# Expert tiles of a two-layer GNN and MoE kernel: later token transposes, the fetch and the gate moved, fewer pads awaited, and fillers on TensorE

## The chip, the cores and the metric

The kernel runs on one core of one Trainium2 chip. The metric is device time in microseconds (us) of one execution. The engines are TensorE (PE, its weight loads PEld), VectorE (DVE), ScalarE (ACT), GpSimd (POOL) and SyncE (SP); each takes its instructions in program order, and they wait for one another by semaphores. ACT, SP and POOL also issue DMAs, each on its own queue.

## The reference

x has 2048 rows (tokens) of 256, adj is 2048 x 2048. Everything is float32.

```python
x = x + gnn0(LN(x), adj)      # two graph convolutions with D^-1/2 adj D^-1/2, relu between
x = x + ffn0(LN(x))           # 16 experts, the 2 best of a softmax, H = 1024
x = x + gnn1(LN(x), adj)      # relu(A_norm @ H_in @ W), A = adj + I
x = x + ffn1(LN(x))           # 8 experts, the 2 best, renormalized

# ffn0, in full
probs = softmax(x @ Wg + bg); topk_vals, topk_idx = top_k(probs, 2)
h = relu(einsum('bsd,edh->ebsh', x, W1) + b1)
ex = einsum('ebsh,ehd->ebsd', h, W2) + b2
out = einsum('bse,ebsd->bsd', sparse, ex) + x
out = (out - mu) * rsqrt(var + 1e-5) * gamma + beta
# ffn1: gelu in place of relu, no LN at the end
```

## The kernel before

**Stages.** `gnn12()` computes the first graph convolution and half of the second; `rows(0)` ends it row tile by row tile, normalizes the rows, computes gates and the place of each token in its expert's list, and POOL writes each normalized row with its gates and its number (288 wide) twice into `xs_d`, sorted by expert. `experts(0)` runs the experts over tiles of 128 such rows. `combine()` normalizes the sum of their outputs, adds it to R (the residual), normalizes again, multiplies by the third graph weight (Wg3) and begins the product with the adjacency matrix. `rows(1)` and `experts(1)` follow as in layer 0.

**Precision.** Matrix products are split: an operand is a rounded high part (hi) and the rest (lo), and three matmuls hi·hi, lo·hi, hi·lo stand for one. So each operand passes twice: ACT writes the hi part, DVE (for w2, POOL) the lo part.

**An expert tile.** Layer 0 has 40 tiles, layer 1 has 36. Tile t goes through the engines like this, every engine in the order given:

- ACT: the activation of the two halves of h (hrow, L914); x_hi(t+1) (L895) from the transposed tokens in PSUM; the side copy (L897: gates and token numbers of the tile, 32 columns); fetch(t+3) (L878 to L881: a table load, register work, the DMA of the token tile xg); a look into the table; if tile t is the first of its expert, w1hi of the next expert (L885, two passes); hThi (L929, two passes); weigh(t−1) (L902: y times gate); if it opens an expert, w2hi.
- DVE: h plus bias (L1374) twice; x_lo(t+1) (L1351); in an opening tile w1lo (L1345, two passes); add_b2(t−1) (L1359); hTlo (L1388) twice.
- PE: the token transposes x_t(t+2) (L1709), down(t−1) (L1728 to L1730, 24 matmuls), the transposes of h (L1717, 8), up(t+1) (L1701 to L1703, 12 matmuls).
- POOL: in an opening tile w2lo (L569); the copy of the token numbers (L557); the scatter with addition of y(t−1) (L561), which is issued only when the scatter before it has landed.
- SP: `load(e, slot)` (L354 to L358) brings the raw weights and the biases of expert e as soon as the buffers are free.

An expert's weights are thus split during the first tile of the expert before it. Token tiles have two buffers, and so have y, the split weights and the transposed tokens in PSUM.

**Starts of the expert stages.** SP writes one tile of dummy rows behind each expert's list, the pads: 16 in layer 0, 8 in layer 1 (L364 to L366), and only then loads the weights of experts 1 to 3. ACT issues the DMA of xg for tile 0 behind the scatters of the rows and the first pad (L948), then waits for all pads, then fetches tile 1 and does x_hi(0).

**combine().** DVE adds beta to R in one instruction (L1244) and then takes five groups of row tiles (2, 2, 4, 4, 4) through statistics (`stat`), a power of the variance on POOL (L450), the shift −mean·rstd (L1225), ACT's normalization, gamma and addition; the same statistics again on the sum, and ACT's xn (L752) = rstd·R + shift. PE transposes xn (`turn`, L1607) and multiplies by Wg3 (`project`, L1617), ACT and DVE write the hi and lo parts of the result, scaled by dis (D^-1/2).

## Time and profile before

| what | us |
|---|---|
| median of 3 timed runs (1113.06 to 1117.82) | 1113.5 |
| the profiled execution, its own time | 1115.57 |
| its span in the trace | 1113.9 |
| PE busy, share of the span | 939.4, 84% |
| DVE busy | 619.0, 56% |
| ACT busy | 522.0, 47% |
| POOL busy | 387.4, 35% |
| expert tiles of layer 0, 304.62 to 632.20 | 327.58 |
| expert tiles of layer 1, 832.88 to 1100.00 | 267.12 |

The two expert stages take over half of the span. The profile's window table gives each engine's busy time in a stretch and the clock that TensorE was granted there, as a share of the full 2.4 GHz. The list of waits groups the idle time ahead of an engine's instructions by what ended it; "issue" stands where the trace shows nothing that did. In a timeline, a row is an instruction or a run of like ones, and a bracket at its end is the engine's idle time before it. The rows that the prediction uses follow the change.

### The profile page before, as it was taken

To read this page: it belongs to the slowest core of one execution; us is meant where nothing else is said; L and a number is where in the kernel's file an instruction comes from. 1 tells how busy PE (TensorE), PEld (TensorE's weight loads), DVE (VectorE), ACT (ScalarE), POOL (GpSimd) and SP (SyncE) were. 2 spreads that over 40 slices of the span, in tenths; PEclk is the share of its full clock that TensorE was granted. 3 is DMA by queue.
4 is the path that set the end of the run, shared out by engine and by line. 5 is a ranking of instruction groups with operands and counts; after the bars stand their busy time and mean duration, and the time that the engine had idled before them with its cause. 6 is when DMAs were issued, how large, how long until landed. Compare 5 with 4: busy or idle time off the path is not lost.

```text
span 1113.9 us, 22822 instructions
## 1 busy us (share of the span) xinstructions
PE 939.4 (84%) x6022; PEld 833.0 (75%) x6023; DVE 619.0 (56%) x1348; ACT 522.0 (47%) x952; POOL 387.4 (35%) x360
## 2 busy tenths in 40 slices
PE   7899999996389879998998646899748999999995
PEld 6557789985278768887877535899728898898884
DVE  7744566787165544545545456578736555545442
ACT  5243444442165645556545235454416545545541
POOL 3010002365035444444344321336623343234321
PEclk9999999998599988998998968999959999999998
DMA  9800012223655665646456291512365445344221
GB/s 369 335 0 1 20 57 87 70 74 112 217 149 178 211 191 179 184 134 187 104 165 208 29 371 82 193 51 79 103 209 167 109 129 139 78 95 134 40 36 25
DMA packets 82893, 147.67 MB, mean 133 GB/s; under 512 B 7696, under 2 KB 66448, under 8 KB 78736
## 3 DMA queue, kind: packets, MB, share of 16 engines
q1 hardware_dynamic: 57008, 115.42, 29.4%
q0 software_dynamic: 14016, 19.41, 9.2%
q10 hardware_dynamic: 11808, 12.10, 3.7%
q8 instruction: 30, 0.49, 0.2%
q14 instruction: 31, 0.25, 0.1%
HBM read 119.21 MB, written 27.69 MB: 132 GB/s over the span
## 4 chain that ended last, share of the span: by engine, by line
PE 54%; DVE 15%; issue 8%; ACT 8%; DMA 5%; POOL 3%; ACTq 3%; SPq 2%; DVEq 1%; POOLq 0%
PE PS L1728 6%; PE PS L1730 5%; PE PS L1729 5%; PE PS L1701 5%; PE PS L1703 5%; PE PS L1702 5%; PE PS L1717 4%; PE PS L1467 3%; DMA xg<-xs_d 3%; DVE hTlo L1388 2%; PE PS L1520 2%; PE PS L1525 2%; POOL powers L450 2%; PE PS L1521 2%; PE PS L1481 2%
## 5 line engine op out<-in xcount | busy, mean ns | idle before, releaser
L1728 PE MATMUL PS<-w2hi,hThi 128*128 (+1 forms) x608 | 186.9, 307 | 34.5 <-DVE hTlo L1388 33.6
L1730 PE MATMUL PS<-w2hi,hTlo 128*128 (+1 forms) x608 | 180.6, 297 | 0.0
L1729 PE MATMUL PS<-w2lo,hThi 128*128 (+1 forms) x608 | 180.4, 297 | 0.0
L1728 PEld LDWEIGHTS PS<-w2hi,hThi 128*128 128x128 f32 x608 | 125.0, 206 | 41.0 <-issue 40.7
L914 ACT ACTIVATE hrow<-hrow 128x512 f32<-128x512 f32 x152 | 93.0, 628 | 123.7 <-DVE hrow L1374 123.3
L1701 PE MATMUL PS<-w1hi,xThi 128*128 (+1 forms) x312 | 131.9, 423 | 18.9 <-DVE xTlo L1351 14.6
L1520 PE MATMUL PS<-Xhi,Uhi 128*128 128x256 f32 x512 | 130.1, 292 | 11.7 <-ACT Uhi L671 7.8
L1374 DVE TENSOR_TENSOR hrow<-PS,b_bc 128x512 f32<-128x512 f32 x152 | 101.4, 687 | 63.0 <-PE PS L1703 43.1
L1044 DVE TENSOR_TENSOR Ulo<-AT,Uhi 128x1024 fp32r<-128x1024 f32 x86 | 105.0, 1227 | 53.6 <-ACT Uhi L671 53.2
L569 POOL TENSOR_TENSOR w2lo<-raw,w2hi 128x1024 f32 (+1 forms) x44 | 113.1, 2790 | 49.3 <-issue 49.3
L929 ACT ACTIVATE hThi<-PS 128x512 fp32r<-128x512 f32 x152 | 82.1, 592 | 97.8 <-PE PS L1717 97.8
L1729 PEld LDWEIGHTS PS<-w2lo,hThi 128*128 128x128 f32 x608 | 125.2, 206 | 0.0
L1521 PE MATMUL PS<-Xlo,Uhi 128*128 128x256 f32 x512 | 125.2, 283 | 0.0
L1730 PEld LDWEIGHTS PS<-w2hi,hTlo 128*128 128x128 f32 x608 | 125.1, 206 | 0.0
L1703 PE MATMUL PS<-w1hi,xTlo 128*128 (+1 forms) x312 | 125.1, 401 | 0.0
L1702 PE MATMUL PS<-w1lo,xThi 128*128 (+1 forms) x312 | 124.1, 398 | 0.0
L1388 DVE TENSOR_TENSOR hTlo<-PS,hThi 128x512 fp32r<-128x512 f32 x152 | 97.7, 684 | 20.4 <-ACT hThi L929 20.0
L1520 PEld LDWEIGHTS PS<-Xhi,Uhi 128*128 128x128 f32 x512 | 97.6, 191 | 14.8 <-issue 9.9
L450 POOL TENSOR_TENSOR powers<-to_pow,half 128x1 f32<-128x1 f32 (+2 forms) x46 | 52.6, 1144 | 145.4 <-DVE to_pow L1077 93.5
L671 ACT ACTIVATE Uhi<-AT 128x1024 fp32r<-128x1024 f32 x86 | 88.8, 1049 | 22.0 <-PE PS L1482 14.0
L1521 PEld LDWEIGHTS PS<-Xlo,Uhi 128*128 128x128 f32 x512 | 97.8, 191 | 0.1
L561 POOL DMA_INDIRECT acc_d<-y_sb,idx_use x40 | 65.4, 1634 | 88.5 <-ACT y_sb L902 71.8
(190 smaller groups left out, 1730.7 us busy)
## 6 DMA issues: line engine op xcount, KB each, us to landing
raw<-in_L_ffn_W_dram SPq DMA_DIRECT2D x48, 1024.0 KB, 5.2
AT<-in_adj_dram SPq DMA_DIRECT2D x32, 1024.0 KB, 14.6
b_bc<-in_L_ffn_b_dram SPq DMA_DIRECT2D x24, 512.0 KB, 5.6
xg<-xs_d ACTq DMA_DIRECT2D x82, 144.0 KB, 2.6
R<-in_x_dram SPq DMA_DIRECT2D x8, 512.0 KB, 4.6
xs_d<-dummy SPq DMA_DIRECT2D x26, 144.0 KB, 1.8
b_bc<-in_L_ffn_b_dram SPq DMA_DIRECT2D x24, 128.0 KB, 5.6
out_dram<-R SPq DMA_DIRECT2D x16, 128.0 KB, 1.7
```

Source lines behind the costliest of these rows:

```text
L569: pool.tensor_tensor(w2lo[:, slot_w, 4 * q:4 * q + 4, :].rearrange("p a c d -> p (a c) d"), raw2[:, 4 * q:4 * q + 4, :], w2hi[:, slot_w, 4 ...
L1044: dve.tensor_tensor(unit_dst(Ulo[n % 2][:], n), unit_src(n), unit_dst(Uhi[n % 2][:].bitcast(F32), n), ALU.subtract).then_inc(S("alo"), 1)
L1374: dve.tensor_tensor(hrow[:, b * BANK:(b + 1) * BANK], PS[:, H_PS[b], :], bias, ALU.add).then_inc(S(f"h_biased{l}"), 1)
L1388: dve.tensor_tensor(hTlo[:, b * HCB:(b + 1) * HCB, :], PS[:, HT_PS[b], :].rearrange("p (c t) -> p c t", c=HCB), hThi[:, b * HCB:(b + 1) * ...
L1520: pe.matmul(PS[:, o_bank(l, m), 0:D], hi, Xhi[:, j, :], start=(j == 0), stop=False)
L1521: ins = pe.matmul(PS[:, o_bank(l, m), 0:D], hi, Xlo[:, j, :], start=False, stop=False)
L1701: pe.matmul(PS[:, H_PS[b], :], xThi[:, k, :], hi, start=(k == 0), stop=False)
L1702: pe.matmul(PS[:, H_PS[b], :], xThi[:, k, :], lo, start=False, stop=False)
L1703: ins = pe.matmul(PS[:, H_PS[b], :], xTlo[:, k, :], hi, start=False, stop=(k == KD - 1))
L1728: pe.matmul(yp, hThi[:, k, :], hi, start=(k == 0), stop=False)
L1729: pe.matmul(yp, hThi[:, k, :], lo, start=False, stop=False)
L1730: ins = pe.matmul(yp, hTlo[:, k, :], hi, start=False, stop=(k == HC - 1))
```

## The change

- **x_t one tile later.** PE transposes the tokens of tile t+1, not t+2, at the start of tile t; the extra x_t(0, 1) ahead of the first tile goes.
- **fetch behind the hThi passes.** ACT issues fetch(t+3) behind hThi. In the first tile it waits there for the pads that are left.
- **Side copy on DVE**, behind x_lo.
- **Gate as scale of the relu, layer 0 alone.** DVE copies the gate of the tile's expert into gate_col, a column per tile, ahead of the h biases; ACT's relu takes it as its scale; add_b2 becomes b2·gate + y in one instruction and is the last step ahead of the scatter. Layer 1 keeps weigh.
- **Pads.** SP loads expert 1 ahead of the pads. ACT waits for the first four pads ahead of fetch(0, 1) and x_hi(0), and for the rest in the first tile.
- **POOL.** The row scatters wait for one semaphore (gates) where they waited for three. Behind the issue of the last y scatter POOL signals `scattered`, for which DVE's addition of beta waits.
- **Centred rows in combine.** xn is R − mean; its shift is written with the statistics. rstd goes into dsr = dis·rstd (`scale3`), the scale of the hi and lo parts behind project.
- **Fillers on PE.** 12 transposes behind the matmul of the totals and 30 behind those of the tables, in both layers, and 5 matmuls of 512 columns in combine ahead of turn(0), all into PSUM areas that are overwritten later.

```diff
@@ sync, expert_loads
+                load(1, 1)
                 sp.wait_ge(S("pads"), l + 1)
                 for e in range(E):
...
-                    sp.dma_start(xs_d[l][ds(row, P), :], dummy[:]).then_inc(S(f"pad_first{l}" if e == 0 else f"pad_rest{l}"), 16)
-                for e in range(1, 4):
+                    sp.dma_start(xs_d[l][ds(row, P), :], dummy[:]).then_inc(S(f"pad_first{l}" if e == 0 else f"pad_next{l}" if e < 4 else f"pad_rest{l}"), 16)
+                for e in range(2, 4):
                     load(e, e)
@@ gpsimd
-                pool.wait_ge(S("slots"), NBT * l + b + 1)
                 pool.wait_ge(S("gates"), NBT * l + b + 1)
-                pool.wait_ge(S("xn_r"), NT * l + n + 1)
...
                 scatter(pair, 1)
+                pool.sem_inc(S("scattered"), 1)
@@ scalar, combine
-                        ins = act.activation(xn3[:, T % UB, :], R[:, T, :], ACT.Identity, bias=nshift[:, T:T + 1],
-                                             scale=rstd[:, T:T + 1])
+                        ins = act.activation(xn3[:, T % UB, :], R[:, T, :], ACT.Identity, bias=nshift[:, T:T + 1])
...
+                    act.wait_ge(S("scale3"), g + 1)
...
-                                       scale=dis[:, 1, T:T + 1]).then_inc(S("s3_hi"), 1)
+                                       scale=dsr[:, T:T + 1]).then_inc(S("s3_hi"), 1)
@@ scalar, experts
-                    act.activation(side[:, ds((t % XB) * SIDE, SIDE)], xg[odd][:, D:RW], ACT.Copy).then_inc(S(f"side{l}"), 1)
...
                         act.activation(hrow[:, b * BANK:(b + 1) * BANK], hrow[:, b * BANK:(b + 1) * BANK],
-                                       func).then_inc(S(f"h_act{l}"), 1)
+                                       func, scale=gate_col[:, odd:odd + 1] if l == 0 else 1.0).then_inc(S(f"h_act{l}"), 1)
                     x_hi(t + 1, 1 - odd)
-                    fetch(*tile_at(pair, odd, 3))
...
                     if first:
+                        act.wait_ge(S(f"pad_rest{l}"), 16 * (E - 4))
+                    fetch(*tile_at(pair, odd, 3))
+                    if first:
                         for q in range(2):
                             split2_dyn(0, q)
                     else:
-                        weigh(*tile_at(pair, odd, -1), e_before)
+                        if l == 1:
+                            weigh(*tile_at(pair, odd, -1), e_before)
...
-                act.wait_ge(S(f"pad_rest{l}"), 16 * (E - 1))
+                act.wait_ge(S(f"pad_next{l}"), 16 * 3)
@@ vector, combine
                     dve.tensor_scalar(vare[:, tiles], mv[:, tiles, 1], LN_EPS, None, ALU.add).then_inc(S("cmb_vare"), 1)
+                    if src is R:
+                        dve.tensor_scalar(nshift[:, tiles], mv[:, tiles, 0], -1.0, None, ALU.mult).then_inc(S("x_shift3"), 1)
...
+                def scale3(g, n):
+                    tiles = slice(*GROUPS[g])
+                    dve.wait_ge(S("cmb_rstd"), n)
+                    dve.tensor_tensor(dsr[:, tiles], dis[:, 1, tiles], rstd[:, tiles], ALU.mult).then_inc(S("scale3"), 1)
...
                 dve.wait_ge(S("gb_in"), 48)
+                dve.wait_ge(S("scattered"), 1)
...
-                shift_c(0, 3, "x_shift3")
+                scale3(0, 3)
@@ vector, experts
+                    dve.tensor_copy(side[:, ds((t % XB) * SIDE, SIDE)], xg[odd][:, D:RW]).then_inc(S(f"side{l}"), 1)
...
+                    b2 = b2_bc[:, ds(e % 4, 1), :].rearrange("p a d -> p (a d)")
+                    if l == 0:
+                        dve.wait_ge(S("gate_col"), t + 1)
+                        dve.scalar_tensor_tensor(y_sb[odd][:], b2, gate_col[:, odd:odd + 1], PS[:, Y_PS, 0:D],
+                                                 ALU.mult, ALU.add).then_inc(S(f"y_ready{l}"), 1)
...
+                    if l == 0:
+                        dve.wait_ge(S(f"side{l}"), t + 1)
+                        if not (first or second):
+                            dve.wait_ge(S(f"y_ready{l}"), t - 1)
+                        dve.tensor_copy(gate_col[:, odd:odd + 1], side[:, ds((t % XB) * SIDE + GATE - D + e, 1)]).then_inc(S("gate_col"), 1)
@@ tensor
+                for n in range(12):
+                    pe.transpose(PS[:, XT0_PS[0], 0:P], ident, ident)
                 pe.wait_ge(S("tval"), l + 1)
...
+                for n in range(30):
+                    pe.transpose(PS[:, XT0_PS[0], 0:P], ident, ident)
...
                 pe.wait_ge(S("gb_in"), 48)
+                pe.wait_ge(S("cmb_vare"), 1)
+                for n in range(5):
+                    pe.matmul(PS[:, P3_PS[1], :], ident, Wg3[:].rearrange("p k d -> p (k d)"), start=True, stop=True)
                 turn(0)
...
-                    x_t(pair + 1, odd)
+                    x_t(*tile_at(pair, odd, 1))
...
-                x_t(0, 1)
                 tile(0, 0, first=True)
```

On ACT, in an expert tile of layer 0 from behind x_hi on, the side copy, the fetch (L878 to L881) and the W1 passes, which a tile runs only if it opens an expert, stand like this before (hThi follows):

```order
L897 ACTIVATE side<-xg_131 128x32
L878 TENSOR_LOAD table
L878 ISA x2
L881 ISA
L881 DMA xg_131<-xs_d 128x288
L924 REGISTER_ALU
L924 COMPARE_AND_BRANCH
L884 ISA
L885 ISA
L885 ACTIVATE w1hi<-raw_120 128x1024
```

and, at the same place, now (x_hi is L897 here, and nothing stands between it and the first of these rows):

```order
L924 COMPARE_AND_BRANCH
L886 ISA
L887 ISA
L887 ACTIVATE w1hi<-raw_122 128x1024
L887 ISA
L887 ACTIVATE w1hi<-raw_122 128x1024
L924 UNCONDITIONAL_BRANCH
L929 ACTIVATE hThi<-PS 128x512 x2
L880 TENSOR_LOAD table
L880 ISA x2
L883 ISA
L883 DMA xg_133<-xs_d 128x288
```

The side copy has left the engine, and the five rows of the fetch stand behind the two hThi passes.

On PE, at the start of the expert stage of layer 0, where up(0) ends and tile 0 begins, before:

```order
L1703 MATMUL PS<-w1hi_122,xTlo_135 128x512
L1709 MATMUL PS<-ident_50,xg1_132 128x128 x2
L269 TENSOR_LOAD table_88
L269 ISA x2
L1709 MATMUL PS<-ident_50,xg0_131 128x128 x2
L1717 MATMUL PS<-ident_50,hrow_130 128x128 x8
```

and now:

```order
L1734 MATMUL PS<-w1hi_124,xTlo_137 128x512
L271 TENSOR_LOAD table_89
L271 ISA x2
L1740 MATMUL PS<-ident_50,xg1_134 128x128 x2
L1748 MATMUL PS<-ident_50,hrow_132 128x128 x8
```

Tile 0 now holds the transposes of tile 1 (xg1), and those of tile 2 (xg0) have moved into the next tile.

On SP, between the biases of expert 0 and the first pad, before:

```order
L361 DMA b_bc<-in_L_ffn_b_dram 128x1024
L362 DMA b_bc<-in_L_ffn_b_dram 128x256
L365 TENSOR_LOAD pad_row
L365 ISA x2
L366 ISA
L366 DMA xs_d<-dummy 128x288
```

and now:

```order
L363 DMA b_bc<-in_L_ffn_b_dram 128x1024
L364 DMA b_bc<-in_L_ffn_b_dram 128x256
L356 DMA raw_122<-in_L_ffn_W_dram 128x2x1024
L357 DMA b_bc<-in_L_ffn_b_dram 128x1024
L359 DMA raw_123<-in_L_ffn_W_dram 128x8x256
L360 DMA b_bc<-in_L_ffn_b_dram 128x256
L368 TENSOR_LOAD pad_row
L368 ISA x2
L369 ISA
L369 DMA xs_d<-dummy 128x288
```

The four DMAs of expert 1's weights and biases stand ahead of the first pad.

## Rows read from the trace of the kernel before

**Rows 1.** windows: us, then engines' busy time, granted clock, DMA share, GB/s
```profile
304.62:632.20 327.58, 292.72 (x1840) 262.63 (x1838) 167.90 (x267) 179.17 (x338) 141.64 (x109) 0.94 0.55 163
...
832.88:1100.00 267.12, 249.95 (x1656) 226.50 (x1654) 137.88 (x227) 136.85 (x277) 94.91 (x84) 0.98 0.39 100
```

**Rows 2.** timeline of PE: start us, us, instruction; a smooth tile
```profile
320.85 1.04 PE L1717 MATMUL PS<-ident,hrow 128*128 128x128 f32 x8
...
327.59 1.04 PE L1717 MATMUL PS<-ident,hrow 128*128 128x128 f32 x8
```

**Rows 3.** PE's waits, whole span: us in total, times, longest us
```profile
PE PS L1728 <- DVE hTlo L1388: 33.6, 20, 2.5
...
PE PS L1709 <- DMA xg<-xs_d: 21.7, 12, 6.1
...
PE PS L1709 <- issue: 5.1, 5, 1.6
...
PE PS L1701 <- DVE w1lo L1345: 4.0, 1, 4.0
```

**Rows 4.** timeline, an opening tile of layer 0; brackets: idle before, releaser
```profile
451.50 0.36 ACT L895 ACTIVATE xThi<-PS 128x256 fp32r<-128x256 f32 x1
...
452.15 0.34 ACTq L881 DMA_DIRECT2D xg<-xs_d  x1
...
453.57 2.01 ACT L885 ACTIVATE w1hi<-raw 128x1024 f32 x2 [1.59 <-issue]
...
454.84 2.36 DVE L1345 TENSOR_TENSOR w1lo<-raw,w1hi 128x1024 f32 x2 [2.53 <-ACT w1hi L885]
...
458.87 0.36 PE L1728 MATMUL PS<-w2hi,hThi 128*128 x1 [1.85 <-DVE hTlo L1388]
...
463.31 0.93 PE L1717 MATMUL PS<-ident,hrow 128*128 128x128 f32 x7
```

**Rows 5.** timeline of PE, an opening tile with a smaller gap
```profile
332.91 0.38 PE L1728 MATMUL PS<-w2hi,hThi 128*128 x1 [1.31 <-DVE hTlo L1388]
...
335.89 0.38 PE L1717 MATMUL PS<-ident,hrow 128*128 128x128 f32 x2
```

**Rows 6.** fetches of xg (L881), all of them, and the longest wait for one
```profile
DMA to landing us min/median/max: 2.0/2.6/8.4
...
597.46 0.69 PE L1709 MATMUL PS<-ident,xg 128*128 128x128 f32 x2 [3.77 <-DMA xg<-xs_d]
```

**Rows 7.** timeline, start of the expert stage of layer 0
```profile
277.21 17.36 SPq L366 DMA_DIRECT2D xs_d<-dummy  x16
...
285.74 0.69 PE L1709 MATMUL PS<-ident,xg 128*128 128x128 f32 x2 [5.87 <-DMA xg<-xs_d]
...
297.34 0.38 ACT L895 ACTIVATE xThi<-PS 128x256 fp32r<-128x256 f32 x1 [23.78 <-issue]
...
298.24 0.80 PE L1701 MATMUL PS<-w1hi,xThi 128*128 128x512 f32 x1 [11.80 <-DVE xTlo L1351]
```

**Rows 8.** timeline, start of the expert stage of layer 1
```profile
822.40 0.69 PE L1709 MATMUL PS<-ident,xg 128*128 128x128 f32 x2 [6.08 <-DMA xg<-xs_d]
...
825.04 0.38 ACT L895 ACTIVATE xThi<-PS 128x256 fp32r<-128x256 f32 x1 [14.84 <-issue]
```

**Rows 9.** timeline, end of the experts of layer 0 and combine
```profile
632.64 4.42 DVE L1244 TENSOR_TENSOR R<-R,gb_bc 128x4096 f32<-128x4096 f32 x1
...
634.31 4.19 POOL L561 DMA_INDIRECT acc_d<-y_sb,idx_use  x1 [2.54 <-ACT y_sb L902]
...
656.25 3.78 PE L1617 MATMUL PS<-Wg,xnT 128*128 128x256 f32 x8 [1.28 <-ACT xnT L763]
...
671.22 1.82 POOL L450 TENSOR_TENSOR powers<-to_pow,half 128x4 f32<-128x4 f32 x1 [13.42 <-DVE to_pow L1216]
```

**Rows 10.** scatters (L561): duration ns min/median/max, and time to landing
```profile
L561 POOL DMA_INDIRECT acc_d<-y_sb,idx_use x40: 1552/1567/4193, 316.5 to 634.3; - x40
...
DMA to landing us min/median/max: 3.7/4.8/9.6
```

More of the change, by code:

```diff
@@ L90, in moe_gnn_kernel @@
         nshift = lasting("nshift", [P, NT], F32)
+        dsr = lasting("dsr", [P, NT], F32)
         b1_col = lasting("b1_col", [P, KD], F32)
@@ L124, in moe_gnn_kernel @@
         idx_use = lasting("idx_use", [P, 2], I32)
+        gate_col = lasting("gate_col", [P, 2], F32)
         shared = top[0]
@@ L977, in experts @@
                 pair = act.value_load(last[0:1, l:l + 1], min_val=SURE[l] // 2 - 1, max_val=SURE[l] // 2 + RUN * RUNS[l] - 1)
-                weigh(pair, 1, E - 1)
+                if l == 1:
+                    weigh(pair, 1, E - 1)
                 for odd in range(2):
@@ L1250, in combine @@
                 added(1)
-                shift_c(0, 3, "x_shift3")
-                shift_c(1, 4, "x_shift3")
+                scale3(0, 3)
+                scale3(1, 4)
                 loaded(2)
@@ L1259, in combine @@
                 a_lo(V0 + 1)
-                shift_c(2, 6, "x_shift3")
+                scale3(2, 6)
                 loaded(3)
@@ L1264, in combine @@
                 s3_lo(2)
-                shift_c(3, 8, "x_shift3")
+                scale3(3, 8)
                 a_lo(V0 + 2)
@@ L1271, in combine @@
                 s3_lo(3)
-                shift_c(4, 10, "x_shift3")
+                scale3(4, 10)
                 a_lo(V0 + 4)
@@ L1352, in x_lo, with add_b2 @@
                                       xThi[:].bitcast(F32), ALU.subtract).then_inc(S(f"x_lo{l}"), 1)
-                def add_b2(pair, odd, slot):
+                    dve.tensor_copy(side[:, ds((t % XB) * SIDE, SIDE)], xg[odd][:, D:RW]).then_inc(S(f"side{l}"), 1)
+                def add_b2(pair, odd, e):
                     t = 2 * pair + odd
@@ L1358, in add_b2 @@
                         dve.wait_ge(S(f"y_out{l}"), 16 * (t - 1))
-                    dve.tensor_tensor(y_sb[odd][:], PS[:, Y_PS, 0:D], b2_bc[:, ds(slot, 1), :].rearrange("p a d -> p (a d)"),
-                                      ALU.add).then_inc(S(f"y_biased{l}"), 1)
+                    b2 = b2_bc[:, ds(e % 4, 1), :].rearrange("p a d -> p (a d)")
[3 more added lines that the diff above has]
+                                                 ALU.mult, ALU.add).then_inc(S(f"y_ready{l}"), 1)
+                    else:
+                        dve.tensor_tensor(y_sb[odd][:], PS[:, Y_PS, 0:D], b2, ALU.add).then_inc(S(f"y_biased{l}"), 1)
                 def tile(pair, odd, first=False, second=False, seen=None, ahead=False):
@@ L1384, in tile @@
                                 split1_dyn(e, k)
-                        add_b2(*tile_at(pair, odd, -1), e_before % 4)
+                        add_b2(*tile_at(pair, odd, -1), e_before)
                     for b in range(HB):
@@ L1418, in experts @@
                 pair = dve.value_load(last[0:1, l:l + 1], min_val=SURE[l] // 2 - 1, max_val=SURE[l] // 2 + RUN * RUNS[l] - 1)
-                add_b2(pair, 1, (E - 1) % 4)
+                add_b2(pair, 1, E - 1)
             gnn12()
```

2 lines of the change are left out of this document (1 added, 1 removed).

## The prediction

> **What bounds the kernel now.** I read the windows table first, by stage. In the two expert stages TensorE (PE) is busy 89% and 94% of the time, no other over 55% but PE's own weight loads [rows 1]. So PE is the bound there, and what it loses are the waits ahead of its instructions. A tile without any wait lasts 327.59 − 320.85 = 6.74 us [rows 2]. The 40 tiles of layer 0 take 327.58 us, 8.19 each, and the 36 of layer 1 take 267.12, 7.42 each [rows 1]: 58.0 and 24.5 us over the smooth pace, 82.5 together, which caps what any change inside the tiles can give.
>
> The list of PE's waits says where it goes [rows 3]: 33.6 us ahead of the down matmuls (L1728) for hTlo, 21.7 and 5.1 us ahead of the token transposes (L1709), 4.0 us for w1lo. The opening tile in [rows 4] shows the first kind. ACT ends x_hi at 451.86 (451.50 + 0.36), makes the side copy, issues the fetch at 452.15, starts the W1 pass (L885) only at 453.57 after 1.59 us of "issue", DVE's w1lo follows at 454.84 for 2.36 us, then add_b2 and hTlo, and down starts at 458.87, 1.85 us late. 20 tiles have such a wait, 13 in layer 0 and 7 in layer 1; 22 tiles open an expert. A second loss comes with it: down then lasts 463.31 − 458.87 = 4.44 us at the lower clock, while after a gap of 1.31 us it lasts 335.89 − 332.91 = 2.98 [rows 5]. Eleven of the 20 tiles show the long form: the ten with gaps of 1.83 us or more, and one with two gaps in a row (0.74 and 0.89).
>
> **The change, part by part.**
>
> *Openings (fetch and side copy leave ACT's path).* Behind x_hi ACT has 453.57 − 451.86 = 1.71 us until the W1 pass. The side copy goes to DVE behind x_lo, the fetch with its table load, register work and DMA goes behind the hThi passes; only the look (about 0.3) stays. I take 1.4 us earlier for w1hi, hence for w1lo, hTlo and down. The 20 gaps, read off the timeline, are 0.36 to 2.54 us (33.6 in all [rows 3]); cutting 1.4 from each, not below zero, leaves 7.9 of 33.6. In layer 0 DVE gains a small copy (gate_col) ahead of the h biases, about 0.2 us, and where a loop starts it is not hidden; I add 0.35 us at two tiles, 0.7. So 33.6 − 8.6 = 25.0 us. Of the 4.0 us wait for w1lo another 1.4. No remaining gap reaches 1.83 us (the largest is 1.14), so the 11 long downs become short: 11 × (4.44 − 2.98) = 16.1. Sum **42.5**. The rest of the gate change (relu(g·h) = g·relu(h), one STT in place of add and weigh) takes 0.51 us and a hand-over off the way to the scatter; nobody on PE's path waited for that.
>
> The fetch is now issued later: in this tile the W1 passes would end at 453.57 + 2.01 − 1.4 = 454.2, the hThi passes some 1.1 later, the fetch 1.3 after that, at 456.6 instead of 452.5 (452.15 + 0.34). So by 4.1 us in an opening tile and by about 2 less, the W1 passes, in another. Its x_t comes a tile (6.7 us) later, so its slack grows by 2.6 to 4.6 us. It sits ahead of w2hi, whose user, POOL's w2lo, is wanted only a tile later.
>
> *Token transposes one tile later.* Landing takes 2.0 to 8.4 us, median 2.6; the 8.4 made the 3.77 us gap at 597.46 [rows 6]. The other waits inside the stages are 1.7 us or less each, so the longer slack covers them, and that one but for 1 us at most. Of the 21.7 us, 5.87 [rows 7] and 6.08 [rows 8] are the stage starts and stay: 9.75 go. The 5.1 of "issue" stand ahead of the same instruction five times and I count them as the same cause. The down behind 597.46 ran at the lower clock too, at least 4.44 − 2.98 = 1.5 more. Sum **16.3**; between 10 (the issue waits are something else) and 17.
>
> *Own pads first.* In layer 0 SP issues 16 pads in 17.36 us from 277.21, 1.085 each, and ACT's x_hi(0) waits for them until 297.34, though x_t(0) ran at 285.74 [rows 7]. Now 4 pads are enough: issued by 281.6, while xg0 itself is issued after the scatters as before. x_hi(0) can follow x_t(0) by 0.8 us, at 286.5: 10.8 earlier. The first weights load that now stands ahead of the pads runs against the row scatters: I take off 0.8 (0 to 3). **10.0**. In layer 1 x_hi(0) comes at 825.04 and could come at 822.40 + 0.8 [rows 8]: **1.8**. The 12 (or 4) other pads are awaited in the first tile behind hThi: 277.21 + 17.36 = 294.6 plus about 2 us to land, against a first tile whose hThi passes would end near 295; 0 to 2 us late on ACT, which the longer slack of that fetch covers.
>
> *Combine.* After the last down of layer 0 the y goes add_b2, weigh (632.94, 0.51), scatter 634.31, and this scatter takes 4.19 us of POOL while DVE's beta addition (L1244, 4.42 us) runs; the other 39 take 1.57 [rows 9, 10]. Now the addition waits until the scatter is issued, and has the scatter's landing (3.7 us or more [rows 10]) and the loads of yacc behind it to end unseen. Gain 0.7 for weigh and hand-over, 2.6 for the scatter. Here the rows say that the addition slowed the scatter, once in one run. The Trainium skill (SBUF — State Buffer, Who interferes with whom) says of it that a tensor_tensor takes only the shared read interface, and was seen not to stall DMA descriptor generation, which needs the write interface (this is inferred there). By that rule the 2.6 us would not come back and the result would be 2.6 us longer; the row (4.19 against 1.57) speaks against it.
>
> The second normalization needs only the mean now: xn of group 2 waits for POOL's power, 1.82 us at 671.22 [rows 9], and the shift behind it (0.2): 2.0 earlier. For the first groups the same could give up to 2.4 (nshift is written with vare), but the adjacency rows that the next products need are issued one behind another on SP's queue, so I take 0.7. The five filler matmuls run while PE waits for its first work. Behind that wait the 8 matmuls of project(0) take 3.78 us [rows 9]; if this is 1.2 GHz, half of it, 1.9 less a little, comes back: 1.8. Sum **7.8**, between 4 and 10.
>
> *Fillers in the routing.* 12 and 30 transposes, at 0.13 us each (1.04 for 8 [rows 2]) some 5.5 us, lie in PE's waits for tval and for xg (5.87 [rows 7]). The table matmuls run about when the first pad is issued or 3 us later, so the 30 end by 277.2 + 3 + 3.9 = 284; only after 285.74 could they harm. What they may give: up(0) starts at 298.24 after 11.80 us of waiting, its first matmul takes 0.80 us [rows 7], at 1.2 GHz its 12 cost about 2 us more than they need, in either layer. PE would still be idle for two pieces of about 1.8 us between, so I take **1.0** for both layers, between −0.5 and 4.
>
> **The sum.** 42.5 + 16.3 + 10.0 + 1.8 + 7.8 + 1.0 = 79.4 us off the profiled execution's 1115.57 us (1.7 us more than its span): 1036.2. The median of the three timed runs (1113.5) lies 2.1 under it: **1034 us**.
>
> **Rivals.** *The openings are not shortened* because another chain ends last there (DVE's own order: it has the side copy and gate_col more, or raw weights arriving late). For it: 0.4 us are added to DVE per tile. Against: DVE waits 2.53 us for w1hi ahead of 454.84 [rows 4]. Then 42.5 stay: 1034 + 42.5 = 1076. 5%.
>
> *The clock still falls.* Gaps shorten, but the lower clock comes back at openings, whose PE stays waiting up to 1.1 us at shorter intervals. Against: the nine gaps of 1.59 us and less left it high. It costs the 16.1: 1050. 12%.
>
> *The scatter chain becomes the bound; slower.* POOL issues scatter t only when scatter t−1 has landed, 3.7, 4.8 or 9.6 us after issue [rows 10], and some 1.35 us after it, so 6.15 us per tile at the median, 1 to 2 more where w2lo (some 5 us) stands between. DVE's add_b2 waits for the scatter two tiles back. Denser tiles put scatters, fetches and weights closer together; if landing lengthened to 6.8 us in the mean, a tile would last 8.15 us, (8.15 − 7.82) × 76 = 25 us over the present mean of 7.82 ((327.58 + 267.12)/76), while 20.6 us (pads, combine, fillers) stay gained: 1113.5 + 25 − 20.6 = 1118. From a mean of 6.75 us on it is slower than before. Against: the chain has 0.57 us per smooth tile to catch up, and layer 0's y is ready 0.9 us sooner. 3%. Short of that point, some waits for scatters, 0 to 3 us in all, may remain in layer 0.
>
> **Chances.** About the forecast (1018 to 1045) 72%; the clock case 12%; openings unshortened 5%; a mixture of half-gains at 1056 to 1070 3%; better than 1018, with up(0) at the full clock, all gaps gone and combine at its upper bound (3 + 8.6 + 2.2 + 1), 5%; slower 3%. So the range is **1018 to 1056**: its upper end is the clock case plus 6 us (POOL waits 3, contention at the start 2, combine 1). A measurement of this kernel can tell about 0.5% from no change: faster 0.95, same 0.02, slower 0.03.
>
> **What would show it.** In the changed kernel's profile: down's waits for hTlo at 9 us or less in sum and no down over 3.1 us behind them; no wait of token transposes for xg but at the two stage starts; stages of about 288 us (40 tiles) and 249 us (36 tiles); x_hi(0) within 1 us of x_t(0) in both layers; the last scatter of layer 0 at 1.6 us; xn of group 2 directly behind its statistics. I am wrong if DVE's add_b2 waits for scatters tile after tile, if w1hi still starts 1.5 us behind x_hi, or if the clock of the layer 0 stage stays at 0.94.

## Result: 1085.6 us, 2.6% faster, a third of the gain that was forecast

| | us |
|---|---|
| before, median of 4 runs beside the changed kernel | 1113.3 |
| changed, median of 4 runs (1084.35 to 1085.93) | 1085.6 |
| ratio, with its 95% interval | 0.974 (0.971 to 0.977) |
| span in the trace, before and changed | 1113.9, 1082.7 |
| forecast | 1034 (1018 to 1056) |

The direction was right. Of 79 us, 28 came. The lines of the changed kernel have moved: the token transposes are L1740 (L1709 before), down L1759 to L1761 (L1728), the transposes of h L1748 (L1717), hTlo L1412 (L1388), the beta addition L1257 (L1244), the scatter L562 (L561), DVE's side copy L1366, project L1645 (L1617).

The windows of the two expert stages, to set beside [rows 1] (time, then PE, weight loads, DVE, ACT, POOL, clock, DMA share, GB/s):

```profile
296.87:605.80 308.93, 281.39 (x1840) 249.28 (x1838) 210.07 (x347) 165.53 (x259) 142.94 (x109) 0.99 0.59 173
805.06:1068.60 263.54, 248.17 (x1656) 223.73 (x1654) 162.25 (x264) 135.72 (x242) 97.34 (x84) 0.99 0.40 100
```

308.9 and 263.5 us for 40 and 36 tiles, against 327.6 and 267.1, where some 288 and 249 were expected. The granted clock is 0.99 in both; before it was 0.94 and 0.98. So the clock came back as forecast, and the time is lost elsewhere. DVE is busy for 210 us in layer 0, 42 more than before, though the change adds it 15 us of work there: 40 side copies of 0.17 us, 40 copies of the gate of 0.14, and 40 additions of b2 that last 0.05 longer. PE's waits, beside [rows 3]:

```profile
PE PS L1759 <- DVE hTlo L1412: 25.3, 31, 1.6
...
PE PS L1740 <- DMA xg<-xs_d: 12.2, 2, 6.8
PE PS L1740 <- issue: 8.3, 7, 2.0
...
PE PS L1748 <- ACT hrow L915: 4.8, 3, 3.2
```

The waits of down for hTlo did not go from 33.6 to 8.6 us but to 25.3, in 31 places where there were 20. The "issue" waits of the token transposes, counted as gone, are now 8.3. And there is a wait that [rows 3] does not have at all, 4.8 us for the activated h. Its largest part, 3.17 us, is the weights: the stage is denser, and ACT waits 5.99 us ahead of w2hi until a load of SP has landed, with the activation of the next h behind it.

```profile
406.28 2.00 ACT L892 ACTIVATE w2hi<-raw 128x1024 f32 x2 [5.99 <-DMA b_bc<-in_L_ffn_b_dram]
...
408.95 0.90 PE L1748 MATMUL PS<-ident,hrow 128*128 128x128 f32 x3 [3.17 <-ACT hrow L915]
```

One place of layer 1 shows where the 25.3 come from, the tile behind an opening (timeline; brackets: idle time and its releaser):

```profile
833.30 5.23 POOL L570 TENSOR_TENSOR w2lo<-raw,w2hi 128x1024 f32 x2
...
834.57 0.42 DVE L1364 TENSOR_TENSOR xTlo<-PS,xThi 128x256 fp32r<-128x256 f32 x1 [1.55 <-ACT xThi L897]
...
834.91 3.67 DVE L1366 COPY side<-xg 128x32 f32 x1
...
838.83 1.27 DVE L1412 TENSOR_TENSOR hTlo<-PS,hThi 128x512 fp32r<-128x512 f32 x2
...
840.30 0.38 PE L1759 MATMUL PS<-w2hi,hThi 128*128 x1 [1.31 <-DVE hTlo L1412]
```

POOL works on w2lo from 833.30 to 838.53. DVE's x_lo, a subtraction that reads PSUM, takes its usual 0.42 us beside it. The side copy that follows, 32 columns from SBUF to SBUF, takes 3.67 us and ends at 838.58, just behind POOL. The subtraction for hTlo, whose input was ready at 836.7, starts at 838.83, and down starts 1.31 us late. All 78 side copies (duration min/median/max in ns):

```profile
L1366 DVE COPY side<-xg x78: 170/170/3687, 291.6 to 1061.2; 128x32 f32 x68, 128x32 f32<-128x32 f32 x10
```

The median is 0.17 us; read off the timeline, 20 of the 78 take over 1 us, 62 us together: 13 in layer 0, mostly 3.4 us, and 7 in layer 1, one for each opening, six of them at 3.7. Each of the 20 ends 0.04 or 0.05 us behind the end of POOL's second pass of w2lo. Two more, 0.73 us at 397.25 and 0.31 at 560.63, end as closely behind a first pass.

### The profile page after: what moved, and what is told of

It is laid out like the page before. It is cut to its first block and busy times, and to the rows that moved or that the text cites. A ratio compares the mean times of both kernels' runs of the same rounds, so it can differ in the third digit from the quotient of the medians.

```text
span 1082.7 us, 23072 instructions
## 1 busy us (share of the span) xinstructions
PE 941.7 (87%) x6112; PEld 829.4 (77%) x6113; DVE 684.8 (63%) x1471; ACT 503.9 (47%) x834; POOL 392.7 (36%) x360
## 5 line engine op out<-in xcount | busy, mean ns | idle before, releaser
L1759 PE MATMUL PS<-w2hi,hThi 128*128 (+1 forms) x608 | 179.2, 295 | 26.7 <-DVE hTlo L1412 25.3
L1761 PE MATMUL PS<-w2hi,hTlo 128*128 (+1 forms) x608 | 172.6, 284 | 0.0
L1760 PE MATMUL PS<-w2lo,hThi 128*128 (+1 forms) x608 | 172.5, 284 | 0.0
L1759 PEld LDWEIGHTS PS<-w2hi,hThi 128*128 128x128 f32 x608 | 116.8, 192 | 36.6 <-issue 36.3
L1760 PEld LDWEIGHTS PS<-w2lo,hThi 128*128 128x128 f32 x608 | 117.0, 192 | 0.0
L1761 PEld LDWEIGHTS PS<-w2hi,hTlo 128*128 128x128 f32 x608 | 117.0, 192 | 0.0
L1412 DVE TENSOR_TENSOR hTlo<-PS,hThi 128x512 fp32r<-128x512 f32 x152 | 97.4, 681 | 8.8 <-ACT hThi L929 8.8
L1364 DVE TENSOR_TENSOR xTlo<-PS,xThi 128x256 fp32r<-128x256 f32 x78 | 33.1, 425 | 108.3 <-ACT xThi L897 108.3
L915 ACT ACTIVATE hrow<-hrow,gate_col 128x512 f32<-128x512 f32 x80 | 54.4, 718 | 94.7 <-DVE hrow L1398 94.5
## 6 DMA issues: line engine op xcount, KB each, us to landing
AT<-in_adj_dram SPq DMA_DIRECT2D x32, 1024.0 KB, 14.6
```

The costliest lines, as they stand in the source:

```text
L1412: dve.tensor_tensor(hTlo[:, b * HCB:(b + 1) * HCB, :], PS[:, HT_PS[b], :].rearrange("p (c t) -> p c t", c=HCB), hThi[:, b * HCB:(b + 1) * ...
L1759: pe.matmul(yp, hThi[:, k, :], hi, start=(k == 0), stop=False)
L1760: pe.matmul(yp, hThi[:, k, :], lo, start=False, stop=False)
L1761: ins = pe.matmul(yp, hTlo[:, k, :], hi, start=False, stop=(k == HC - 1))
```

## The experiments

Every kernel was timed in turn with the kernel before, whose medians in the four rounds of comparisons were 1114.0, 1115.6, 1115.4 and 1114.7; in the changed kernel's own round it was 1113.3. Differences between kernels are given in the medians; the ratios to the kernel before can put such a difference up to 3 us higher or lower.

### Is it the copy, or DVE's load?

The same copy as another instruction, in the same place:

```diff
-dve.tensor_copy(side[:, ds((t % XB) * SIDE, SIDE)], xg[odd][:, D:RW])
+dve.tensor_reduce(side[:, ds((t % XB) * SIDE, SIDE)], xg[odd][:, D:RW].unsqueeze(2), AX.X, ALU.add)
```

> The changed kernel, with DVE's side copy written as a reduction over an axis of length 1: same engine, place in the order, data and result, another instruction. Theory A (a copy between two SBUF tiles takes DVE's both ports, one pair of them shared with POOL, and stands still while POOL's w2lo runs): the copies of 1.7 to 3.7 us become 0.2 us each, the waits of down behind openings go, layer 1 is 9 us shorter, layer 0 about 11, time 1066 us. Theory B (DVE has too much to do behind an opening, or the copy waits for something else): the instruction still takes up to 3.4 us or the waits move elsewhere, 1085 us.

1071.5 us, ratio to before 0.962 (0.959 to 0.965). The reduction (durations in ns) and down's wait:

```profile
L1366 DVE TENSOR_REDUCE side<-xg x78: 174/176/179, 294.1 to 1046.7; 128x32 f32 x68, 128x32 f32<-128x32 f32 x10
```

```profile
PE PS L1759 <- DVE hTlo L1412: 12.9, 16, 1.5
```

No reduction takes over 179 ns. The waits of down halve; the 35 steps between the first and the last tile start of layer 1 take 247.6 us instead of 256.9, the 9 us that theory A named, the 39 of layer 0 take 297.3 instead of 301.0, where 11 were named. These 13.0 us are the copy's. The span fell by 14.6; the rest lies where the kernels are the same, 2.4 us lost ahead of layer 0's first tile and 4 gained between the two expert stages, and is not explained. Theory B is out: work and order are the same. What stood still was this copy, and only while POOL worked on w2lo. The Trainium skill (SBUF — State Buffer, Who interferes with whom) states it: copies can run in a mode that takes the port pair that VectorE shares with GpSimd, whoever holds the pair blocks the other fully, and a tensor_reduce on trn2 never contends. The trace agrees where it can: the held copies end with POOL's pass (3.67 us), and the reductions take 0.18. That a copy on DVE blocks POOL in turn, no run here shows: w2lo takes 2.93 us in the median in the changed kernel and 2.94 before.

The same from the other side, the copy on ACT as before:

```diff
 # vector, x_lo
-dve.tensor_copy(side[...], xg[odd][:, D:RW])
 # scalar, x_hi, its last line
+act.activation(side[...], xg[odd][:, D:RW], ACT.Copy)
```

> The changed kernel with the side copy back on ACT, directly behind x_hi, as before; all else as changed. Theory A: the stalls on DVE go (20 us), the 0.22 us return to the opening path of ACT (22 x 0.22 = 4.8, less where the gap is zero): 1069 us, the waits of down for hTlo about 13 us in sum. Theory B (the stall is not the copy's): 1085 us or more.

1069.2 us, 0.959 (0.956 to 0.962), as expected by theory A; the steps take 295.2 us in layer 0 and 246.9 in layer 1. Down's wait:

```profile
PE PS L1759 <- DVE hTlo L1412: 14.7, 19, 1.6
```

So the forecast's step that the copy goes to DVE at no price cost 14 to 16 us in the medians.

And the copy's move alone, made on the kernel before:

```diff
 # scalar, behind x_hi(t + 1), ahead of the fetch
-act.activation(side[:, ds((t % XB) * SIDE, SIDE)], xg[odd][:, D:RW], ACT.Copy)
 # vector, behind x_lo(t + 1)
+dve.tensor_copy(side[:, ds((t % XB) * SIDE, SIDE)], xg[odd][:, D:RW])
```

> The kernel before with one edit: the side copy on DVE behind x_lo. Theory A: copies of about 3.4 us behind most of the 22 openings, each delaying hTlo by over 1 us, less 0.2 us of ACT's path in each opening: 1127 us, slower than before by some 14. Theory B: DVE has room for 0.17 us and ACT's path is shorter by 0.22 us: 1110 us.

1205.6 us, 1.082 (1.078 to 1.086): 92 us slower, not 14. The direction is theory A's, the size is not. The side copy and PE's wait for tokens:

```profile
L1352 DVE COPY side<-xg x78: 170/172/3691, 298.6 to 1183.7; 128x32 f32 x68, 128x32 f32<-128x32 f32 x10
```

```profile
PE PS L1709 <- DMA xg<-xs_d: 83.5, 27, 6.1
```

The copies stall as in the changed kernel. But here the fetch stands on ACT directly behind x_hi and waits until the side copy has left its buffer, so each stall holds ACT, the W1 passes and the tokens of the next tile but one (ACT's waits for the side copy are 86.6 us ahead of hThi, 17 times, and 44.3 ahead of w1hi, 22 times): 83.5 us of waits for tokens in 27 places, where before there were 21.7 in 12. In the changed kernel the fetch stands behind hThi, and no token transpose inside its stages waits for a DMA. I had priced the two moves one by one; they depend on each other.

### What do the fetch and the transposes alone give?

The kernel before with these two edits alone:

```diff
 # scalar
-fetch(*tile_at(pair, odd, 3))           # behind x_hi
...
+fetch(*tile_at(pair, odd, 3))           # behind the hThi passes
 # tensor
-x_t(pair + 1, odd)
+x_t(*tile_at(pair, odd, 1))
...
-x_t(0, 1)
```

> The kernel before with two edits alone: fetch(t+3) behind the hThi passes and x_t one tile later; side copy on ACT, weigh, pads and combine as before. Theory J (these two carry the gain in the expert tiles): stages of 295 and 247 us for the 39 and 35 steps between first and last tile, against 320 and 261, waits of down about 14 us, 1113.5 - 38 = 1075 us. Theory K (the gate as the relu's scale, which brings y to the scatter earlier, is needed for it): DVE waits for scatters in layer 0, stage of layer 0 at 305 or more, 1085 us.

1080.7 us, 0.969 (0.966 to 0.973): these two edits alone are faster than the whole change (1085.6). PE's waits:

```profile
PE PS L1728 <- DVE hTlo L1388: 13.4, 18, 2.2
...
PE PS L1709 <- issue: 10.5, 11, 2.4
```

The steps of layer 1 take 247.1 us, those of layer 0 297.2, as theory J says; DVE's waits for scatters did not come, so layer 0 did not need the gate's move. The total is nearly 6 us over the expectation, which had been worked out from 1113.5 less 38: the two stages gave 36, the span fell by 35.2, and the kernel before took 2 us more in this round. The "issue" waits are still there, 10.5 us in 11 places. Their places answer what they are, here in the changed kernel:

```profile
542.27 0.43 PE L1740 MATMUL PS<-ident,xg 128*128 128x128 f32 x2 [2.01 <-issue]
...
1035.75 0.43 PE L1740 MATMUL PS<-ident,xg 128*128 128x128 f32 x2 [1.65 <-issue]
```

In the changed kernel six of the seven stand at tiles 32, 34, 36, 38 of layer 0 and the like in layer 1, where the loop over pairs of tiles that may be unused begins a round; before, these tiles had their x_t waits too (1.29, 0.73, 3.77 and 0.61 us in layer 0). The queue of PE's weight loads shows what fills the gap ahead of 542.27, three table loads with register work behind each (durations in ns):

```profile
L271 PEldq TENSOR_LOAD <-table x3: 303/309/310, 540.0 to 541.5; - x3
```

ACT's queue has branches and four table loads there, from 540.2 to 543.6. It is the loop's control, not the tokens, and no later transpose takes it away.

### The last scatter and the beta addition

In the changed kernel (DVE's addition, POOL's scatter):

```profile
607.15 4.42 DVE L1257 TENSOR_TENSOR R<-R,gb_bc 128x4096 f32<-128x4096 f32 x1 [0.76 <-POOLq L612]
607.25 5.76 POOL L562 DMA_INDIRECT acc_d<-y_sb,idx_use  x1 [2.19 <-DVE y_sb L1376]
```

The signal `scattered` was given by POOL's queue at 607.03, and the scatter began 0.2 us after it, 0.10 us behind the addition. So the addition runs beside the scatter from its first moment, and the scatter takes 5.76 us, not 4.19 as in [rows 9]. Both times the scatter ends 1.44 us behind the end of the addition: at 613.01 and 611.57 here, at 638.50 and 637.06 there.

```diff
-dve.wait_ge(S("scattered"), 1)
+dve.wait_ge(S("y_all"), 1)      # given when the scatter has landed
```

> The changed kernel with the beta addition waiting for the landing of the last scatter, in place of the signal scattered. In the changed kernel the addition began at 607.15 and the scatter at 607.25, so that signal comes before the scatter's descriptors are made, and the scatter took 5.76 us. Theory C (the addition slows the scatter, and combine is bound by the adjacency rows that are loaded behind its landing): the scatter takes 1.57 us, lands 4.2 us earlier, the first x tile of layer 1 comes 4 us earlier, 1081.5 us. Theory D (the slow scatter has nothing to do with the addition): 5.76 us remain and the addition now delays the statistics by 1.7 us, 1087 us. Theory E (combine is bound by DVE's chain of statistics): scatter short but only 2.4 us gained, 1083 us.

1079.3 us, 0.969 (0.965 to 0.973), 6.4 us under the changed kernel in the medians and 4.7 in the spans.

```profile
606.72 1.57 POOL L562 DMA_INDIRECT acc_d<-y_sb,idx_use  x1 [3.50 <-DVE y_sb L1376]
...
610.72 4.43 DVE L1257 TENSOR_TENSOR R<-R,gb_bc 128x4096 f32<-128x4096 f32 x1 [4.86 <-POOLq L614]
```

The scatter takes 1.57 us alone, 4.19 where the addition still ran for its first 2.75 us and 5.76 where it ran for its first 4.32. That holds in every trace: 1.57 in the six kernels that add beta behind the landing, 4.19 or 4.20 in the three that begin the addition ahead of the scatter, 5.76 in the six that begin it with the scatter. It looks as if the scatter stood nearly still until the addition was done. Here y has landed 4.7 us after its addition of b2 instead of 8.7, and the first x_t of layer 1 comes 4.6 us earlier, of which 0.8 arose ahead of layer 0's first tile. That is theory C. The passage of the Trainium skill that I had set against this row (same page and section: a tensor_tensor was not seen to stall descriptor generation) does not hold for these two instructions: the measurement decides, and it says that an addition with both inputs in SBUF slows an indirect DMA's issue. The same section says of such a tensor_tensor that it contends with GpSimd's reads of SBUF; whether the scatter was held at such a read, no run here tells.

### Pads, fillers, centred rows

SP's load of expert 1 behind the first four pads, in both layers:

```diff
-load(1, 1)                              # ahead of the loop over the pads
...
+if e == 3:                              # in the loop, behind the fourth pad
+    load(1, 1)
```

> The changed kernel with SP's load of expert 1 behind the first four pads instead of ahead of all of them. In the changed kernel xg of tile 0 was issued at 287.63, before it at 283.49. Theory F (the 2.6 MB of weights compete with the last row scatters, behind which xg0 waits): xg0 is issued near 284, x_t(0) near 286.5; the weights land some 3 us later than the first tile wants them and take back a part, in total 2 us gained, 1083.5 us. Theory G (the scatters are late for another reason): xg0 stays at 287.6 and the first tile waits for its weights: 1087 us.

1090.6 us, 0.977 (0.974 to 0.981), 5 us slower than the changed kernel in the medians and 3.5 by the ratios. The start of layer 0 (the loads, xg of tile 0, x_t(0)), there and in the changed kernel:

```profile
282.16 0.71 SPq L356 DMA_DIRECT2D raw<-in_L_ffn_W_dram  x1
...
284.41 0.40 ACTq L953 DMA_DIRECT2D xg<-xs_d  x1
```

```profile
290.89 0.69 PE L1741 MATMUL PS<-ident,xg 128*128 128x128 f32 x2 [5.68 <-DMA xg<-xs_d]
```

```profile
287.63 0.40 ACTq L952 DMA_DIRECT2D xg<-xs_d  x1
...
290.15 0.69 PE L1740 MATMUL PS<-ident,xg 128*128 128x128 f32 x2 [6.79 <-DMA xg<-xs_d]
290.87 0.38 ACT L897 ACTIVATE xThi<-PS 128x256 fp32r<-128x256 f32 x1 [17.01 <-PE PS L1740]
```

Theory F is right on its first half: with the loads behind, xg0 is issued at 284.41 instead of 287.63. But its landing then takes 6.5 us instead of 2.5, since the weights now arrive at that time. In layer 1, where xg0's issue was not delayed, the same happens and x_t(0) comes 7.0 us behind the issue instead of 2.3. Of the 7.8 us that the span is longer, 4.7 are this in layer 1; layer 0's first tile starts only 0.7 later. The 2.6 MB cost whatever they run beside.

Measured from the start of the last row scatter, xg0 of layer 0 is issued 2.6 to 3.6 us later in the six kernels that load expert 1 behind four pads or more, and 6.0 to 6.5 later in the nine that load it ahead of them. The start of that scatter itself differs by up to 3.4 us between the traces (280.6 to 284.0), whatever the kernel.

With the loads of layer 0 behind the landing of xg0 (and the late side copy and beta addition of the version below):

```diff
-load(1, 1)                              # ahead of the pads; in layer 1 it stays
...
+if e == 3 and l == 0:                   # behind the fourth pad
+    sp.wait_ge(S("xg0_in0"), 16)
+    load(1, 1)
```

> As the kernel with the late side copy on ACT and the late beta addition, and in layer 0 SP loads expert 1 only behind four pads and the landing of xg of tile 0; in layer 1 ahead of the pads, as changed. Theory N (the loads compete first with the scatters of the rows, 4 us, then with xg0 itself, and are wanted 6 us after it at the earliest): x_t(0) at 286.6, no new wait in the first tile, 1060.5 us. Theory O (the first tile then waits for its weights): up to 3 us of waits at its hTlo, 1063 us or more.

1069.0 us, 0.959 (0.956 to 0.961), 4 slower than without. x_t(0) comes at 286.12 as theory N says, and no weights are missed, so theory O's reason is wrong as well. What is missed are the pads: the other twelve are now issued from 289.80 to 303.91, ACT waits for them in the first tile ahead of the fetch, and the next tile's h with it:

```profile
309.15 1.97 PE L1756 MATMUL PS<-ident,hrow 128*128 128x128 f32 x8 [6.41 <-ACT hrow L922]
```

The fillers taken away:

```diff
-for n in range(12):
-    pe.transpose(PS[:, XT0_PS[0], 0:P], ident, ident)
...
-for n in range(30):
-    pe.transpose(PS[:, XT0_PS[0], 0:P], ident, ident)
...
-pe.wait_ge(S("cmb_vare"), 1)
-for n in range(5):
-    pe.matmul(PS[:, P3_PS[1], :], ident, Wg3[:].rearrange("p k d -> p (k d)"), start=True, stop=True)
```

> The changed kernel without its three groups of filler matmuls on PE (12 and 30 transposes in each layer's routing, 5 matmuls in combine). Theory H (each group is followed by another wait, 6.8 us for xg and 3.5 us for xnT, so that the clock is low again where it would be needed): within 1 us of the changed kernel, up(0) at its 4.9 us as with them. Theory I (they bring the clock back): 3 us slower or more, 1089 us.

1085.1 us, 0.974 (0.969 to 0.979): no difference that these runs, 1080.8 to 1089.4, could tell. The first matmul of up(0) takes 0.80 us with and without them. In combine project(0) takes 3.17 us with the fillers and 3.78 without, but it begins 14.9 us behind the scatter's landing with them and 14.3 without, and ends at the same place.

The second normalization as before, with rstd in xn:

```diff
-ins = act.activation(xn3[:, T % UB, :], R[:, T, :], ACT.Identity, bias=nshift[:, T:T + 1])
+ins = act.activation(xn3[:, T % UB, :], R[:, T, :], ACT.Identity, bias=nshift[:, T:T + 1], scale=rstd[:, T:T + 1])
...
-act.wait_ge(S("scale3"), g + 1)
...
-scale3(0, 3)                            # and so for the other groups
+shift_c(0, 3, "x_shift3")
```

> The changed kernel with combine's second normalization as before: xn = rstd*R + shift, which waits for POOL's power, and dis alone as the scale behind project. Theory L (the combine is bound by the adjacency rows that arrive behind the scatter's landing, so the centred rows buy nothing at its end): 1085.6 us within 1.5. Theory M (the prediction: 0.7 + 2.0 us): 1088.4 us.

1091.4 us, 0.977 (0.975 to 0.980). That is 5.7 us more than the changed kernel in the medians and 3.4 by the ratios: theory L is out, and theory M's 2.7 us are rather more. The third group (the transposes of xn, then project), here and in the changed kernel:

```profile
653.20 1.97 PE L1633 MATMUL PS<-ident,xn 128*128 128x128 f32 x8 [1.95 <-ACT xn L754]
656.35 6.51 PE L1643 MATMUL PS<-Wg,xnT 128*128 128x256 f32 x16 [1.18 <-ACT xnT L765]
```

```profile
648.76 3.72 PE L1645 MATMUL PS<-Wg,xnT 128*128 128x256 f32 x16 [1.18 <-ACT xnT L764]
657.41 0.58 PE L1544 MATMUL PS<-Xhi,Uhi 128*128 128x256 f32 x1 [4.93 <-DVE Xlo L1252]
```

Without the wait for POOL's power, PE transposes without a gap and project(2) takes 3.72 us; here it takes 6.51 at the lower clock, behind gaps of 2.54, 1.95 and 1.18 us. The clock is the part that the forecast left out. It also makes this gain no measure against the kernel before: there project(1) took 1.99 us and project(2) 5.16, here they take 3.78 and 6.51. So this version pays for a lower clock that the kernel before did not pay for, and why is not known. The changed kernel's rows show where the gain goes next: behind project(2) PE waits 4.93 us for Xlo, which DVE writes behind the addition of the next group. Before, that wait was 2.15.

Is that order the cause? In the version below, the hi and lo parts of group 2 ahead of group 3:

```diff
+                s3_hi(2)
                 normal(3)
-                s3_hi(2)
...
+                s3_lo(2)
                 added(3)
-                s3_lo(2)
```

> As the kernel with the late side copy on ACT and the late beta addition, and in combine the hi and lo parts of row group 2 stand ahead of the normalization and addition of group 3, on ACT and on DVE. Theory P (centring brings project(2) 4 us earlier and PE then waits 4.93 us for Xlo, which DVE writes only behind the addition of group 3: the gain is given back there): that wait falls under 1.5 us, the stretch from the landing of the last scatter to xg0 of layer 1 is 2 to 3 us shorter, 1062 us. Theory Q (the adjacency rows, or DVE's sum of work in combine, end last anyway): the wait moves to the next group, 1065 us or more.

1067.4 us, 0.958 (0.956 to 0.960), 2.6 slower than without in the medians. Theory P fails: the wait of 4.93 us for Xlo is gone and two others stand for it.

```profile
645.90 0.36 PE L1548 MATMUL PS<-Xhi,Uhi 128*128 128x256 f32 x1 [3.92 <-ACT Uhi L673]
...
651.96 2.07 PE L1553 MATMUL PS<-Xhi,Ulo 128*128 128x256 f32 x8 [3.21 <-DVE Ulo L1054]
```

3.92 us for Uhi, 3.21 for Ulo, and behind them project(3) takes 5.56 us instead of 3.72, at the lower clock. It fits theory Q, that ACT's and DVE's work in combine has to be done by then in any order. Which of the two, or the arrival of the rows, ends last was not told apart.

### Together

The changed kernel with the side copy on ACT behind the hThi passes and the beta addition behind the landing:

```diff
-dve.tensor_copy(side[...], xg[odd][:, D:RW])     # vector, behind x_lo
 # scalar, behind the hThi passes and ahead of the fetch
+side_copy(t + 1, 1 - odd)                        # act.activation(side[...], xg[odd][:, D:RW], ACT.Copy)
...
-dve.wait_ge(S("scattered"), 1)
+dve.wait_ge(S("y_all"), 1)
```

> The changed kernel with two edits: side copy on ACT behind the hThi passes, and the beta addition waits for the landing of the last scatter. Expert 1 is loaded ahead of the pads, as changed. With the loads behind four pads as well it took 1068.4 us, and that edit alone cost 5 us: 1063.5 us. If the 5 us were not the loads': 1068 us.

1064.8 us, 0.953 (0.950 to 0.956): the fastest. The same with the reduction on DVE:

> The changed kernel with the side copy on DVE as a reduction and the beta addition behind the landing: 1071.5 - 5 = 1066.5 us if the two add up; it would stay behind the version with the side copy late on ACT if DVE's 0.17 us per tile count in the openings of layer 0.

1065.7 us, 0.954 (0.952 to 0.957), not told apart from it. And with the pads' edit added, run first:

> The changed kernel with three edits: side copy on ACT, but behind the hThi passes ahead of the fetch; the beta addition waits for the landing of the last scatter; expert 1 is loaded behind the first four pads. If the causes found are right and add up: 1069 (side copy on ACT) - 4 (0.22 us out of ACT's opening path) - 4 (scatter) - 2 (pads) = 1059 us. If the side copy is missed there by POOL and by gate_col, layer 0 grows again: 1065 us or more.

1068.4 us, 0.958 (0.955 to 0.962); the expectation of 1059 had counted 2 us of gain for the pads' edit and 4 for the 0.22 us on ACT's path, of which the first is a loss. The second shows in the stages alone: 294.5 and 246.2 us for their steps, against 295.2 and 246.9 with the side copy directly behind x_hi, 1.4 in all.

## Why the prediction was wrong, point by point

Where the 31.2 us of the span came from, by the starts of tiles and of the named instructions in the two traces (the inner parts are sums over the timeline, from the first to the last tile of each stage):

| part | forecast | measured |
|---|---|---|
| waits of down | 25.0 | 8.1 |
| waits for w1lo and xTlo in the tiles | 1.4 | 1.2 |
| lower clock and refills in the tiles | 16.1 + 1.5 | 13.2 |
| waits of the token transposes in the tiles | 14.8 | 4.9 |
| new waits for the activated h | 0 | −4.8 |
| start of layer 0 | 10.0 | 7.8 |
| last b2 addition to landing | 3.3 | −0.8 |
| landing to x_t(0) of layer 1 | 2.7 + 1.8 | −1.2 |
| x_t(0) to tile 0 of layer 1 | 1.8 | 3.4 |
| fillers in the routing | 1.0 | in the starts |
| last tiles of both layers | 0 | −0.6 |

The forecast is 48 us too high, and 17 of these are waits of down, 10 the token transposes, 10 combine, 5 the waits for h and 4 the clock. Without the stalls of the side copy the time is still 1069 to 1071 us, and 1064.8 with the scatter cleared as well, outside the range that ended at 1056: more than one term had to fail.

- **Openings.** The step that failed is "The side copy goes to DVE behind x_lo", taken at no cost. What it cost is the stall of the copy beside POOL's w2lo, 62 us of copies of which PE felt 13 in the stages and the medians 14 to 16. The path on ACT did shorten as worked out: the W1 pass began 1.71 us behind x_hi before and 0.15 now (medians of the 22 openings), where 1.4 less was forecast. Without the stalls the waits of down are 12.9 us (12.6 in the fastest version), against the 8.6 of the forecast. The rival that the openings are not shortened named the side copy on DVE as its reason, but as 0.4 us of work more, and judged it by DVE's idle time. The idle time was real; what it could not show is what the copy shares with POOL.
- **The clock.** Right in kind: none of the eleven long downs is left behind a wait for hTlo. Two stretches inside the stages still ran at the lower clock, the transposes and up behind the 3.17 us wait at 408.95, and a down of 4.47 us behind the loop's gap of 1.65 at 1035.75 (granted clock 0.70 from 408.95 to 414.50 and 0.64 from 1036.00 to 1040.70). But behind the loop's gaps of 2.01 us at 542.27 and 2.02 at 572.88 down took its 2.97 us, at 1.00. So the reading by the length of the gap (1.83 us and more low, 1.59 and less high) held for the waits of the kernel before and is no rule.
- **Token transposes.** The term of 16.3 was mis-sized. The five "issue" waits, 5.1 us, are the loop's control and are 5.9 at the same places now; of the 3.77 us ahead of tile 36, which the prediction gave to a late landing, 2.02 stay as "issue". What went inside the tiles is 4.9 us, and the down behind that gap is short again, 1.5 or more (it is counted in the row of the clock). Two of the DMA waits that the prediction summed, 0.85 and 0.73 us, belong to the transposes ahead of tile 0 that the change takes out, and stand in the rows of the starts. That makes about 8 us, under the lower bound of 10 that I had set for the case that the "issue" waits are something else, since it took the 3.77 us as all the tokens'.
- **Own pads.** x_hi(0) follows x_t(0) by 0.7 us in both layers, as forecast. The contention of the early loads is 3.7 us (xg0 is issued 6.37 us behind the start of the last row scatter instead of 2.63; in all it comes at 287.63 instead of 283.49), where 0.8 (0 to 3) had been taken off.
- **Combine.** The signal `scattered` comes before the scatter, so 3.3 us became −0.8; the rows' reading of the contention was right. Against the same kernel without them the centred rows are worth 3.4 to 5.7 us and not 2.7. Against the kernel before, project(2) begins 4.2 us earlier relative to the landing (33.7 and 37.8 us behind it), project(3) only 1.2 (49.2 and 50.4), behind the 4.93 us wait for Xlo, and x_t(0) of layer 1 comes 1.2 later. What ends last there stays open.
- **Fillers.** 1.0 forecast in the routing and 1.8 in combine, nothing measured; all groups end ahead of another wait.
- **The rivals.** The scatter chain did not become the bound; DVE waited for scatters 3 times in layer 0, 3.6 us in all (3 times and 3.1 before), and 2.4 us in layer 1, where it was 15.4. Raw weights arriving late, half of the first rival's condition, did come, once (the 3.17 us above). The sum for "better than 1018" in the chances, 3 + 8.6 + 2.2 + 1, gives 1019; the slip changes nothing here.

## What to carry to other kernels

An instruction that moves to another engine must be priced by what it shares there, not by the idle time of that engine: here a small SBUF copy on DVE waited for the end of a long POOL instruction, and a reduction or a subtraction with a PSUM operand in the same place did not. A signal that stands behind an indirect DMA in POOL's program came 0.2 us ahead of the scatter's start; what has to stay clear of the scatter must wait for the landing. Before a wait is booked to an edit, look at where it stands and at the engine's own queue: these repeated at loop starts, and the queue was full of table loads.

## What the runs showed of the hardware

- DVE's copy of 128 x 32 float32 from SBUF to SBUF: 0.17 us alone, up to 3.69 us beside POOL's tensor_tensor of two SBUF inputs; as a tensor_reduce 0.174 to 0.179 us, 78 of 78 times. POOL's passes kept their 2.9 us.
- POOL's indirect scatter of 128 rows of 256: 1.57 us alone, 4.19 with a DVE addition of 128 x 4096 beside its first 2.75 us, 5.76 with one beside its first 4.32, ending 1.44 us behind the addition both times. The addition kept its 4.42 us.
- A copy of one column (128 x 1, the gate, SBUF to SBUF) was not held in either place where it began inside a pass of w2lo (302.56 to 304.95 and 579.28 to 581.69 us): 0.153 us at 303.20, 0.143 at 579.37. All 40:

```profile
L1392 DVE COPY gate_col<-side x40: 135/142/155, 291.8 to 594.4; 128x1 f32 x39, 128x1 f32<-128x1 f32 x1
```

- Weight loads of 2.6 MB beside the fetch of 144 KB: landing after 6.5 us instead of 2.5. Ahead of the row scatters: the fetch that waits for the last of them is issued 6.4 us behind that scatter's start instead of 2.6.
- A table load into a register took 0.27 to 0.31 us on most occasions (median 0.297 of the 554 in the changed kernel); three of them with their register work are the 2.01 us gap of TensorE at a loop start.
